# A reordered softmax pass: values weighted on GpSimd, lane numbers in PSUM, constant products on TensorE

## The chip, the cores and the metric

The kernel runs on one core of one Trainium2 chip. The metric is the device time of one execution in microseconds; of several runs the median is given.

## The reference, cut to what matters

A layer of a graph network over 6250 nodes and 200000 edges, of width 128 with 8 heads. Two message passes come first, then attention over the edges. The part that the change touches is the end of that attention:

```python
logits = (q[dst] * k[src]).sum(-1) * scale + (edge_attr @ ew + eb)
amax = jax.ops.segment_max(logits, dst, num_segments=n)
pe = jnp.exp(logits - amax[dst])
ssum = jax.ops.segment_sum(pe, dst, num_segments=n)
w = pe / jnp.clip(ssum[dst], 1e-06)
o = jax.ops.segment_sum(w[:, :, None] * v[src], dst, num_segments=n)
```

The edges are sorted by `dst`.

## The kernel before

The program is a row of passes with a barrier between them: a table of projections, a conv pass over the edges, a node update, all three again, then a table of q, k and v, the logits pass, the maxima of the nodes, the softmax pass and the last node update. The times of the passes lie in this order in the trace.

The edges are handled in supers of 512 (four tiles of 128), 392 of them (`SUPERS`). The nodes are handled in 49 blocks of 128 (`BLOCKS`). A super meets one block, or two where a block's edge falls in it; `span` (L577) loads that range of blocks from a small table on the chip into registers, by a register load on each engine that needs it (L580).

`softmax_pass` (L1436) computes the last three lines of the reference without the division, and the sum of the weights along with the sum of the weighted values. Each engine runs its own program over the supers by the helper `slots` (L85): in turn i, a stage with the lag n handles super i − n. The lags are `MAXIMUM, BELOW, LOAD_V, EXPONENT, WEIGHT, SCATTER = 1, 2, 2, 3, 4, 5` (L1460), and a super has buffers by its number modulo four or two. Engines meet only by semaphores, and each does its own instructions in the order written.

- SyncE loads a super's destinations, spread to all partitions (L1468), and its rows of v (L1473, two turns later).
- ScalarE names, for each block, which edges go to which node: `sm_apart` (L644), then `sm_pick` (L648), two instructions of 128x512. In the same turn, before that, it takes the exponent of the super three turns back (L1520), which writes the last 8 of the 136 columns of `sm_vals`.
- TensorE, in its turn, does first the SCATTER of the super five turns back: for each block it waits for the compare `hot`, for `vals` and for a free bank, then issues four fp32 products of 128x136 (L743, two records each in the trace). After the last block one product of a single column (L749) tells that `vals` is free. Then comes the MAXIMUM of the super one turn back: a product with zeros (L1500), the products with `sm_pick` that fetch each edge's maximum (L663), and a closing product with zeros (L1504), whose end raises `maxima`.
- VectorE, in its turn, does SCATTER first: for each block a compare (L708) that makes `sm_hot` by testing each edge's node against a row of node numbers, and an add (L729) of the sums that TensorE made one pair before. Then BELOW of the super two turns back: it waits for `maxima` and for the exponent of two supers before, adds up the three parts of the maximum (a reduce, L1551) and subtracts it from the logits (L1553). Then WEIGHT of the super four turns back: it multiplies v by the exponents (L1559).
- GpSimd makes the row of node numbers at the start of the pass (6272 numbers, L756) and then has no work; VectorE turns them into fp32 (L759).

The compare of a block writes `hot[r % 2]`. A second block of the same super writes the same buffer, so its compare waits until the products of the first block are done (L707). In TensorE's program the loop of the range and its registers stand ahead of the products (L1490, L1491).

Of the kernel before, what the change touches and what calls it, by code (L numbers as in the profile page):

```python
# [24 lines left out]
F32 = mybir.dt.float32  # L25
# [84 lines left out]
def build(nc, io, out):  # L110
    ctx = ExitStack()
    with ctx:
# [1323 lines left out]
        def softmax_pass():  # L1436

            with ExitStack() as st:
# [6 lines left out]
                def deep(name, shape, dt=F32):  # L1445
# [4 lines left out]
                zeros = b("zeros", [2, TILES * 3 * HEADS], BF16)  # L1450
# [3 lines left out]
                node_row = dst_parts[:, :, :, :].rearrange("p b k c -> p (b k c)")[:, 0:2 * NODES].bitcast(F32).rearrange("p (b n) -> p b n", n=P)  # L1454
                S = edge_sems("sm", ("set", "nodes", "picked", "hot", "sums", "sums_free", "sp_paced",
                                     "act_paced", "maxima", "maxima_used", "below", "weight", "vals", "vals_free"), ("dst_in", "v_in"))
                scatter = Scatter("sm", S, hot, ACC_W, 5)
                MAX = (0, 1)

                MAXIMUM, BELOW, LOAD_V, EXPONENT, WEIGHT, SCATTER = 1, 2, 2, 3, 4, 5  # L1460
                with nc.Block() as block:
# [14 lines left out]
                    @block.gpsimd  # L1476
                    def _(pool):
                        number_nodes(pool, None, node_row, S["nodes"])

                    @block.tensor  # L1480
                    def _(pe):
                        picked, scattered = picks.counters(pe), scatter.counters(pe)
# [5 lines left out]
                        def body(stage):  # L1488
# [40 lines left out]
                    def _(dve):  # L1529
                        scattered, before = scatter.counters(dve), [counter(dve, f"sm_before_{x}", 0) for x in ("block", "bank")]  # L1530
# [6 lines left out]
                        dve.wait_ge(S["sums_free"], 1)  # L1537

                        def body(stage):
# [15 lines left out]
                            if stage(WEIGHT):  # L1555
                                s, r, k = stage(WEIGHT)
                                dve.wait_ge(S["weight"], s + 1)
                                dve.wait_ge(S["v_in"][r], 16 * (k + 1))
# [67 lines left out]
```

## Time and profile before

| | us |
|---|---|
| median of 3 runs | 11444.4 |
| lowest and highest run | 11434.82, 11450.69 |
| the profiled execution | 11432.43 |
| its span, first to last instruction | 11430.6 |

| engine | busy, us | share of the span |
|---|---|---|
| TensorE, products | 7307.1 | 64% |
| TensorE, weight loads | 4702.1 | 41% |
| VectorE | 5571.0 | 49% |
| ScalarE | 4585.7 | 40% |
| GpSimd | 4597.8 | 40% |

The profile is one execution on the chip. Engines are PE (TensorE's products), PEld (its weight loads), DVE (VectorE), ACT (ScalarE), POOL (GpSimd) and SP (SyncE, which here only issues DMAs); a q behind an engine is its queue. L12 is line 12 of the kernel before. A row of the timeline gives the start from the first instruction of the span, the duration, the engine, the line, the operation with what it writes and reads, and in brackets how long the engine had been idle before it and what ended that. The shares are means over all passes, each of which has its own limit, so the rows below are taken from the softmax pass unless they say otherwise. The granted clock of TensorE is given as a share: 1.00 is 2.4 GHz and 0.50 is 1.2 GHz.

### The profile page before, as it was taken

What the parts mean: (1) busy time and instruction counts of PE and PEld (TensorE: products, weight loads), DVE (VectorE), ACT (ScalarE), POOL (GpSimd) and SP (SyncE); (2) the same over time, 40 slices, a digit from 0 to 9 for tenths busy, and PEclk for the clock granted to TensorE, in tenths of its full rate; (3) what the DMA queues carried; (4) which work ended last, traced back from release to release, by engine and by line L of the source; (5) the groups of instructions that cost most, each with busy time, mean ns of one, the idle gap of its engine ahead of it and who ended that gap; (6) DMA issues with size and microseconds to landing.
All of it is one profiled execution on the core that took longest, in us unless ns stands there. A gap on an engine that the chain in (4) does not pass through costs nothing. (4 is left out here: it accounts for less than half of the span.)

```text
span 11430.6 us, 249109 instructions
## 1 busy us (share of the span) xinstructions
PE 7307.1 (64%) x43500; PEld 4702.1 (41%) x43501; DVE 5571.0 (49%) x14407; ACT 4585.7 (40%) x7842; POOL 4597.8 (40%) x4730
## 2 busy tenths in 40 slices
PE   2777777777747777777777444444444444588885
PEld 2444444444434444444444322222222222377664
DVE  5444445444454445454444534433344445566555
ACT  3333333333333333333333234444444555555542
POOL 1555555555515555555555154444444444100000
PEclk8787888887867777888888655555555555555555
DMA  4333333333313333333333154444444444454442
GB/s 138 93 94 93 94 95 94 93 91 89 92 31 93 92 95 95 94 96 94 90 90 92 47 143 136 136 133 133 135 131 127 124 126 124 118 162 150 140 136 87
DMA packets 1002205, 1233.71 MB, mean 108 GB/s; under 512 B 305427, under 2 KB 647422, under 8 KB 1000674
## 3 DMA queue, kind: packets, MB, share of 16 engines
q1 hardware_dynamic: 776358, 718.99, 21.8%
q0 software_dynamic: 225792, 514.10, 16.8%
q8 instruction: 20, 0.33, 0.0%
q14 instruction: 35, 0.29, 0.0%
HBM read 1091.01 MB, written 141.49 MB: 108 GB/s over the span
## 5 line engine op out<-in xcount | busy, mean ns | idle before, releaser
L823 POOL DMA_INDIRECT conv_rows<-src_table,conv_idx x3136 | 3074.8, 980 | 2760.5 <-DMA conv_idx<-in_src_idx 1134.2
L1243 POOL DMA_INDIRECT lg_rows<-kv_table,lg_idx x1568 | 1481.5, 945 | 1882.6 <-issue 1338.7
L663 PE MATMUL ps<-dst_parts,lg_pick 128*128 x5268 | 668.7, 304 | 1728.6 <-ACT lg_pick L648 1445.2
L926 DVE TENSOR_REDUCE conv_var<-conv_sq 128x32 f32<-128x512 f32 x784 | 536.5, 684 | 2287.9 <-ACT conv_sq L887 2002.3
L743 PEld LDWEIGHTS ps<-conv_vals,conv_hot 128*128 128x128 f32 x7024 | 1160.8, 238 | 951.2 <-DVE acc L729 502.7
L887 ACT ACTIVATE conv_sq<-ps 128x512 f32<-128x512 f32 x784 | 468.1, 597 | 2518.2 <-DMA hidden<-in_x_rows 1987.4
L743 PE MATMUL ps<-conv_vals,conv_hot 128*128 128x129 f32 x7024 | 1213.5, 327 | 373.5 <-DVE acc L729 300.4
L663 PEld LDWEIGHTS ps<-dst_parts,lg_pick 128*128 x5268 | 522.4, 133 | 2113.5 <-issue 2081.2
L868 PE MATMUL ps<-conv_y,ident 128*128 128x512 f32 x1568 | 1047.8, 756 | 391.4 <-DVE conv_y L956 364.2
L1391 DVE CUSTOM_DVE_ANT_0 acc<-ps,acc 128x512 f32<-128x512 f32 x976 | 640.9, 689 | 1333.8 <-ACT acc L1306 878.9
L663 PE MATMUL ps<-dst_parts,conv_pick 128*128 x10536 | 960.0, 239 | 404.1 <-issue 377.8
L743 PE MATMUL ps<-sm_vals,sm_hot 128*128 128x136 f32 x3512 | 954.4, 453 | 202.4 <-DVE acc L729 136.4
L648 ACT ACTIVATE conv_pick<-conv_apart,one_col 128x512 f32 x878 | 633.7, 722 | 871.5 <-DMA cols_i<-in_dst_cols 489.7
L847 PE MATMUL ps<-conv_rows,ident_b 128*128 128x512 bf16 x2352 | 778.0, 447 | 283.2 <-issue 275.7
L663 PEld LDWEIGHTS ps<-dst_parts,conv_pick 128*128 x10536 | 710.8, 107 | 600.7 <-issue 529.1
L743 PEld LDWEIGHTS ps<-sm_vals,sm_hot 128*128 128x128 f32 x3512 | 816.0, 330 | 278.5 <-DVE acc L729 212.2
L1306 ACT ACTIVATE acc<-ps,neg_win 128x512 f32<-128x512 f32 x976 | 627.9, 684 | 750.7 <-issue 620.9
L708 DVE TENSOR_TENSOR conv_hot<-conv_node_row,dst_cols 128x512 f32 (+1 forms) x878 | 605.7, 690 | 652.4 <-DMA ranges<-ranges_d 402.6
L644 ACT ACTIVATE conv_apart<-conv_dst,neg_node 128x512 f32<-128x512 f32 x878 | 630.9, 719 | 40.3 <-DMA conv_dst<-dst_rows 20.3
L892 ACT ACTIVATE conv_vals<-ps 128x512 f32<-128x512 f32 x784 | 466.0, 594 | 413.7 <-PE ps L868 222.6
L956 DVE TENSOR_TENSOR conv_y<-conv_y,conv_gamma 128x512 f32<-128x512 f32 x784 | 546.4, 697 | 14.0
L868 PEld LDWEIGHTS ps<-conv_y,ident 128*128 128x128 f32 x1568 | 328.1, 230 | 521.0 <-DVE conv_y L956 466.4
(223 smaller groups left out, 9813.0 us busy)
## 6 DMA issues: line engine op xcount, KB each, us to landing
conv_dst<-dst_rows SPq DMA_DIRECT2D x784, 256.0 KB
acc<-dst_rows SPq DMA_DIRECT2D x392, 256.0 KB
v_edges<-lg_rows SPq DMA_DIRECT2D x392, 256.0 KB
sm_dst<-dst_rows SPq DMA_DIRECT2D x392, 256.0 KB, 3.3
sm_v<-v_edges SPq DMA_DIRECT2D x392, 256.0 KB, 2.6
conv_rows<-src_table,conv_idx POOLq DMA_INDIRECT x3136
conv_ea<-ea_parts SPq DMA_DIRECT2D x784, 36.0 KB
lg_rows<-kv_table,lg_idx POOLq DMA_INDIRECT x1568
```

Source lines behind the costliest of these rows:

```text
L644: act.activation(apart, dst, ACT.Square, bias=neg_node[:, bass.ds(blk, 1)]).then_inc(picks.apart_made, 1)
L648: act.activation(picks.buffer(act, turn), apart, ACT.Relu, bias=one_col[:, 0:1], scale=-1.0).then_inc(picks.made, 1)
L663: last = pe.matmul(to[:, j, :], names, part, start=False, stop=False, skip_group_check=True)
L708: dve.tensor_tensor(hot[:, :, :], node_row[:, bass.ds(blk, 1), :].to_broadcast([P, TILES, P]), dst_cols[:, bass.ds(TILES * s, TILES)].unsq ...
L743: last = pe.matmul(bank(SUMS[g])[:, 0:self.width], self.hot[g][:, j, :], vals[:, j, 0:self.width], start=(j == 0), stop=(j == TILES - 1))
L823: pool.indirect_dma_start(rows[r][:, j, :], None, src_table, bass.IndirectOffsetOnAxis(idx[r][:, j:j + 1], 0)).then_inc(S["rows_in"][r], 16)
L847: last = pe.matmul(bank(MSG[r]).rearrange("p (j c) -> p j c", c=D), ident_b[:, :], rows[r][:, :, p * D:(p + 1) * D], start=(p == 0), stop= ...
L868: pe.matmul(bank(SHIFT[r % 2]).rearrange("p (j c) -> p j c", c=D), ident[:, :], y[r % 2][:, :, :], start=False, stop=True, skip_group_chec ...
L956: dve.tensor_tensor(y[r % 2][:, :, :], y[r % 2][:, :, :], gamma[:, :].unsqueeze(1).to_broadcast([P, TILES, D]), ALU.mult).then_inc(S["gain ...
L1243: pool.indirect_dma_start(rows[r][:, j, :], None, kv_table, bass.IndirectOffsetOnAxis(idx[r][:, j:j + 1], 0)).then_inc(S["rows_in"][r], 16)
L1306: act.activation(far[h], bank(AGAIN[r % 2]), ACT.Square, bias=neg_win[:, bass.ds(w + h, 1)], scale=PEN).then_inc(S["far"], 1)
L1391: dve.tensor_tensor_reduce(masked[h], bank(SPREAD_TO[r % 2]), far[h], 1.0, NEG, ALU.subtract, ALU.max, top[:, h:h + 1]).then_inc(S["top"], 1)
```

## The change

All of it lies in `softmax_pass`. The helper class `Scatter` is no longer used there; its steps are written out, with these differences:

- The multiplication of v by the exponents moves from VectorE to GpSimd, in the same slot (`WEIGHT`, four turns back), with the same semaphores.
- The row of 6272 node numbers is gone. At the start VectorE copies the row 0 to 127 into a PSUM bank (`LANES`) and keeps the first node of each block in a small table (`first`, 49 numbers). The compare takes the edge's node less the block's first node and tests it against that lane row: one `scalar_tensor_tensor` of the same size, with one operand in SBUF, a scalar per partition, and one operand in PSUM.
- TensorE issues two products of the identity with a constant 128x512 bf16 tile for each super (`FILL = 2`), behind the column that frees `vals` and ahead of the super's MAXIMUM. Their result is read by nobody.
- VectorE's turn runs BELOW, then SCATTER; the register load of the super's range stands at its head.
- The compare's wait goes through `hold`, which adds a semaphore increment.

```diff
 pool:
-                        number_nodes(pool, None, node_row, S["nodes"])
+                        pool.iota(first_i[:, :], [[P, BLOCKS]], base=0, channel_multiplier=0).then_inc(S["nodes"], 1)
+                        def body(stage):
+                            if stage(WEIGHT):
+                                s, r, k = stage(WEIGHT)
+                                pool.wait_ge(S["weight"], s + 1)
+                                pool.wait_ge(S["v_in"][r], 16 * (k + 1))
+                                pool.tensor_tensor(vals[r][:, :, 0:D].rearrange("p j (h c) -> p j h c", c=HD),
...
+                                                   ALU.mult).then_inc(S["vals"], 1)
+                        slots(pool, WEIGHT, body)
 pe:
-                                scatter.products(pe, scattered, far, r, vals[r], (S["vals"], s + 1))
+                                enter(pe, scattered)
+                                def products(blk):
...
+                                    pe.wait_ge(S["vals"], s + 1)
+                                    pe.wait_ge(S["hot"], q)
+                                    pe.wait_ge(S["sums_free"], fresh + 1)
+                                    for j in range(TILES):
+                                        last = pe.matmul(bank(SUMS[r % 2])[:, 0:ACC_W], hot[r % 2][:, j, :], vals[r][:, j, :],
+                                                         start=(j == 0), stop=(j == TILES - 1))
+                                    last.then_inc(S["sums"], 1)
+                                    step(pe, scattered)
+                                pairs(pe, far, products)
+                                pe.matmul(bank(SPARE)[:, 0:1], ident_b[:, :], ident_b[:, 0:1], start=True, stop=True).then_inc(S["vals_free"], 1)
+                                for _ in range(FILL):
+                                    pe.matmul(bank(SPARE), ident_b[:, :], constant[:, :], start=True, stop=True)
                             if stage(MAXIMUM):
 dve:
-                        number_nodes(None, dve, node_row, S["nodes"])
+                        dve.tensor_copy(first[:, :], first_i[:, :])
+                        dve.tensor_copy(bank(LANES)[:, 0:P], iota_row[:, :])
+                        dve.memset(constant[:, :], 1.0)
                         def body(stage):
-                            if stage(SCATTER):
-                                s, r, k = stage(SCATTER)
-                                scatter.names(dve, scattered, before, span("dve", s)[0], s, r, node_row)
+                            ends = stage(SCATTER) and span("dve", stage(SCATTER)[0])[0]
                             if stage(BELOW):
...
-                            if stage(WEIGHT):
...
+                            if stage(SCATTER):
+                                s, r, k = stage(SCATTER)
+                                enter(dve, scattered)
+                                def name(blk):
+                                    q = value(dve, scattered[0], 1)
+                                    hold(dve, S["sums"], value(dve, scattered[1], 1), S["dve_paced"])
+                                    dve.scalar_tensor_tensor(hot[r % 2][:, :, :], dst_cols[:, bass.ds(TILES * s, TILES)].unsqueeze(2).to_broadcast([P, TILES, P]),
+                                                             first[:, bass.ds(blk, 1)], lanes, ALU.subtract, ALU.is_equal).then_inc(S["hot"], 1)
+                                    add(q)
...
+                                pairs(dve, ends, name)
```

## Rows read from the trace of the kernel before

**Rows 1.** The page: TensorE's granted clock in 40 slices; one costly group.

```profile
PEclk8787888887867777888888655555555555555555
...
L1391 DVE CUSTOM_DVE_ANT_0 acc<-ps,acc 128x512 f32<-128x512 f32 x976 | 640.9, 689 | 1333.8 <-ACT acc L1306 878.9
```

**Rows 2.** Sums by window: stretch, its us, busy us by engine, clock, DMA.

```profile
10000.00:10100.00 100.00, 89.64 (x484) 74.14 (x484) 64.64 (x159) 53.52 (x96) 0.00 (x0) 0.50 0.56 165
```

**Rows 3.** Tile `sm_vals`: count, ns min/median/max, first and last start, forms.

```profile
L743 PE MATMUL ps<-sm_vals,sm_hot x3512: 279/434/596, 9906.1 to 11303.6; 128*128 128x136 f32 x196
```

**Rows 4.** Waits, 9900 to 11304 us: us in total, times, longest us.

```profile
PE ps L743 <- DVE sm_hot L708: 0.4, 1, 0.4
```

**Rows 5.** Timeline of one turn: start us, us, engine, line, operation.

```profile
10487.81 2.18 PE L743 MATMUL ps<-sm_vals,sm_hot 128*128 128x136 f32 x8 [0.18 <-DVE acc L729]
10488.04 0.26 DVE L1551 TENSOR_REDUCE sm_highest<-ps 128x32 f32<-128x96 f32 x1 [0.43 <-PE ps L1504]
10488.46 0.19 DVE L1553 TENSOR_TENSOR sm_below<-logits,sm_highest 128x32 f32<-128x32 f32 x1 [0.16 <-DVE sm_highest L1551]
10488.57 0.69 DVE L1559 TENSOR_TENSOR sm_vals<-sm_v,sm_vals 128x512 f32<-128x512 f32 x1
...
10489.54 0.69 DVE L708 TENSOR_TENSOR sm_hot<-dst_parts,dst_cols 128x512 f32 x1 [0.28 <-issue]
...
10490.33 0.26 PE L1504 MATMUL ps<-sm_zeros,digit_w 2*128 2x96 bf16 x1
...
10490.65 2.18 PE L743 MATMUL ps<-sm_vals,sm_hot 128*128 128x136 f32 x8
```

**Rows 6.** Timeline at the pass's end, and sums by window of its last products.

```profile
11296.93 0.69 DVE L708 TENSOR_TENSOR sm_hot<-dst_parts,dst_cols 128x512 f32<-128x512 f32 x1 [0.15 <-issue]
...
11297.86 2.18 PE L743 MATMUL ps<-sm_vals,sm_hot 128*128 128x136 f32 x8 [0.38 <-DVE sm_hot L708]
...
11302.74 1.19 PE L743 MATMUL ps<-sm_vals,sm_hot 128*128 128x136 f32 x8 [0.66 <-DVE acc L729]
...
11301.70:11305.00 3.30, 1.57 (x13) 1.21 (x12) 1.20 (x3) 0.00 (x0) 0.00 (x0) 1.00 0.00 0
```

**Rows 7.** Timeline near the pass's start: VectorE waits for the maxima.

```profile
9902.70 0.25 PE L1504 MATMUL ps<-sm_zeros,digit_w 2*128 2x96 bf16 x1 [0.26 <-issue]
...
9902.99 0.26 DVE L1551 TENSOR_REDUCE sm_highest<-ps 128x32 f32<-128x96 f32 x1 [1.18 <-PE ps L1504]
```

**Rows 8.** Line 580, VectorE's register load of a range: ns min/median/max.

```profile
L580 DVEq TENSOR_LOAD <-ranges x1568: 4/305/699, 277.7 to 11301.0; - x196
```

**Rows 9.** Timeline of a super with two blocks.

```profile
10481.54 2.18 PE L743 MATMUL ps<-sm_vals,sm_hot 128*128 128x136 f32 x8 [0.19 <-DVE acc L729]
10483.90 0.69 DVE L708 TENSOR_TENSOR sm_hot<-dst_parts,dst_cols 128x512 f32 x1 [2.55 <-PE ps L743]
...
10484.85 2.18 PE L743 MATMUL ps<-sm_vals,sm_hot 128*128 128x136 f32 x8 [1.13 <-DVE acc L729]
```

**Rows 10.** Conv pass: sums by window, and two timeline rows of 512-column products.

```profile
2003.40:2006.80 3.40, 1.25 (x6) 0.41 (x6) 0.00 (x0) 0.45 (x1) 2.48 (x4) 1.00 0.24 65
2006.80:2010.20 3.40, 1.82 (x13) 1.35 (x13) 0.37 (x1) 1.26 (x4) 0.56 (x1) 0.55 0.23 58
...
2013.60:2017.00 3.40, 3.40 (x13) 2.26 (x12) 3.08 (x8) 1.93 (x3) 2.53 (x3) 0.50 0.50 134
2017.00:2020.40 3.40, 3.40 (x28) 2.45 (x28) 0.44 (x2) 0.00 (x0) 2.21 (x3) 0.95 0.24 65
...
2010.26 0.61 PE L865 MATMUL ps<-conv_beta_rows,conv_ones_b 128*128 128x512 bf16 x1
...
2015.79 1.44 PE L847 MATMUL ps<-conv_rows,ident_b 128*128 128x512 bf16 x3
```

**Rows 11.** Timeline at the pass's start: the row of node numbers.

```profile
9883.70 5.51 POOL L756 IOTA dst_parts<- 128x6272 int32 x1 [61.17 <-POOLq L126]
...
9889.25 3.43 DVE L759 CAST dst_parts<-dst_parts 128x6272 f32<-128x6272 int32 x1 [6.47 <-POOL dst_parts L756]
```

More of the change, by code:

```diff
@@ L1449, in softmax_pass, with counters, enter, step @@
                 apart, picks = b("apart", [P, SUPER]), Picks("sm", b("pick", [P, 2, SUPER], BF16))
-                zeros = b("zeros", [2, TILES * 3 * HEADS], BF16)
+                zeros, constant = b("zeros", [2, TILES * 3 * HEADS], BF16), b("constant", [P, SUPER], BF16)
+                first_i, first = b("first_i", [P, BLOCKS], I32), b("first", [P, BLOCKS])
                 below, highest, vals = b2("below", [P, TILES * HEADS]), b2("highest", [P, TILES * HEADS]), deep("vals", [P, TILES, ACC_W])
                 hot = b2("hot", [P, TILES, P])
-                node_row = dst_parts[:, :, :, :].rearrange("p b k c -> p (b k c)")[:, 0:2 * NODES].bitcast(F32).rearrange("p (b n) -> p b n", n=P)
                 S = edge_sems("sm", ("set", "nodes", "picked", "hot", "sums", "sums_free", "sp_paced",
-                                     "act_paced", "maxima", "maxima_used", "below", "weight", "vals", "vals_free"), ("dst_in", "v_in"))
-                scatter = Scatter("sm", S, hot, ACC_W, 5)
-                MAX = (0, 1)
+                                     "act_paced", "dve_paced", "maxima", "maxima_used", "below", "weight", "vals", "vals_free"), ("dst_in", "v_in"))
+                MAX, LANES, SPARE = (0, 1), 4, 5
+                lanes = bank(LANES)[:, 0:P].unsqueeze(1).to_broadcast([P, TILES, P])
+                def counters(eng):
+                    return [counter(eng, f"sm_{name}", 1) for name in ("scattered", "fresh", "start")]
+                def enter(eng, regs):
+                    reg, fresh, start = regs
+                    eng.reg_mov(fresh, start)
+                    eng.reg_mov(start, reg)
+                def step(eng, regs):
+                    reg, fresh, start = regs
+                    eng.reg_add(reg, reg, 1)
+                    eng.reg_mov(fresh, reg)
+                FILL = 2
                 MAXIMUM, BELOW, LOAD_V, EXPONENT, WEIGHT, SCATTER = 1, 2, 2, 3, 4, 5
@@ L1529, in _ @@
                     def _(dve):
-                        scattered, before = scatter.counters(dve), [counter(dve, f"sm_before_{x}", 0) for x in ("block", "bank")]
+                        scattered, before = counters(dve), [counter(dve, f"sm_before_{x}", 0) for x in ("block", "bank")]
                         dve.sem_inc(picks.used, 2)
-                        number_nodes(None, dve, node_row, S["nodes"])
+                        dve.wait_ge(S["nodes"], 1)
+                        dve.tensor_copy(first[:, :], first_i[:, :])
+                        dve.tensor_copy(bank(LANES)[:, 0:P], iota_row[:, :])
                         dve.memset(vals[0][:, :, :], 0.0)
                         dve.memset(hot[0][:, :, :], 0.0)
+                        dve.memset(constant[:, :], 1.0)
                         dve.memset(zeros[:, :], 0.0).then_inc(S["set"], 1)
@@ L1554, in body @@
                                                   highest[r % 2][:, :].rearrange("p (j h) -> p j h", h=HEADS), ALU.subtract).then_inc(S["below"], 1)
[L1555 to L1562 removed]
+                            if stage(SCATTER):
[7 more added lines that the diff above has]
+                                    add(q)
+                                    dve.reg_mov(before[0], blk)
+                                    dve.reg_mov(before[1], r % 2)
+                                    step(dve, scattered)
+                                pairs(dve, ends, name)
                         slots(dve, SCATTER, body)
@@ L1565, in _ @@
                         dve.wait_ge(S["sums"], q)
-                        scatter.add(dve, q, before)
+                        add(q)
         project("tab1", [w_pair[0][:, 0, :], w_pair[0][:, 1, :]], [b1_row[0], None], src_table, stores=((kept, 16),))
```

15 lines of the change are left out of this document (10 added, 5 removed).

## The prediction

> **What bounds the kernel now.** I read the views in this order. First the page, to place the softmax pass: it fills the last eighth of the span, and the clock row shows TensorE at its lower level, 1.2 GHz, throughout it [rows 1]. The sums by window say the same with numbers: in a stretch of 100 us TensorE is busy for 89.64 us and the granted clock is 0.50 [rows 2]. The tile view gives the counts: 3512 product records, eight to a (super, block) pair, so 439 pairs for 392 supers, which leaves 47 supers with two blocks; first product to last is 11303.6 − 9906.1 = 1397.5 us [rows 3].
>
> Then the waits and the timeline, to see what sets the pace of a turn. VectorE's compare (L708, which makes `sm_hot`) is hardly ever what TensorE waits for: 0.4 us, once [rows 4]. In the timeline the reader should pair the instructions by super. VectorE's turn is compare, add, reduce of the maxima, subtract, weighting. The compare that starts at 10489.54 ends at 10490.23 and serves the products that start at 10490.65; it needed nothing of the maxima products that end TensorE's turn at 10490.33 + 0.26 = 10490.59. TensorE starts products at 10487.81 and 10490.65, every 2.84 us, and the PE works almost without a gap [rows 5]. So TensorE with its own issue work sets the pace, and VectorE is ahead of it.
>
> That the compare comes first in VectorE's turn is what keeps it ahead. The ring around both engines runs over two turns now: compare to products 0.24, products and maxima 2.78, maxima to reduce 0.04, reduce to subtract 0.42, subtract to weighting 0.11, weighting to compare 0.97, compare 0.69, together 5.25 us, or 2.6 us a turn, below 2.84 [rows 5, 6, 7].
>
> **The change, part by part.**
>
> *The reordered turn (the term that decides).* `BELOW` now stands ahead of `SCATTER`. In turn j VectorE waits for the maxima that TensorE issues last in its turn j − 1, reduces and subtracts, and only then makes the compare that TensorE needs first in its turn j. So the ring closes within one turn: products, constant products, maxima, reduce, subtract, compare, products. Queued behind the new wait on VectorE are the compare and the add; TensorE waits for the compare with everything behind it, maxima included. Nothing covers it: neither engine has other work that may go ahead. The turn, at the lower clock:
> - compare's end to first product: 11296.93 + 0.69 = 11297.62 to 11297.86, 0.24 us [rows 6].
> - products to the end of the maxima, from 10487.81 to 10490.59: 2.78 us [rows 5].
> - the constant products, in the middle of that chain: 0.85 us (below).
> - end of the maxima to reduce, where VectorE was really waiting: 9902.70 + 0.25 = 9902.95 to 9902.99, 0.04 us [rows 7].
> - reduce to subtract, start to start: 0.42 us [rows 5].
> - subtract to compare, start to start. No row shows these neighbours. Weighting to compare takes 0.97 us, in which VectorE's queue also loads the super's range, 0.305 us [rows 5, 8]; that load moves ahead of the wait for the maxima and is hidden there. The floor is the subtract itself and one step of issue, 0.19 + 0.16 = 0.35; the ceiling 0.97. I take 0.60, 0.97 less the load and its step, since the remaining steps are the same.
> - the compare: 0.69 us, and so I leave it. It reads its lane row from PSUM; an operation of this size with one operand in PSUM takes 689 ns [rows 1], the old compare 0.69. Half of that is the floor I allow.
>
> Sum 0.24 + 2.78 + 0.85 + 0.04 + 0.42 + 0.60 + 0.69 = 5.62 us for a super of one block. The second block of a super costs today from 10481.54 to 10484.85, 3.31 us, because its compare reuses the buffer and waits for the first block's products [rows 9]; that chain stays.
>
> *The constant products.* Two of 128x512 bf16 a super, between scatter and maxima. Three of that shape in a row took 1.44 us and one alone 0.61 at the lower clock, so each further one (1.44 − 0.61)/2 = 0.42 [rows 10]; two are 0.84, with a load 0.85. At the upper level, 2.4 GHz, I take half, 0.43. Do they raise the clock? In the conv pass it rose after TensorE had been busy for 3.40 of 3.40 us, 512-column products among the work, and fell where only 1.25 of 3.40 were busy [rows 10]; in this pass 90% busy with narrow products did not raise it [rows 2]. Afterwards each turn has an unbroken run of about 3.6 us and then 2 us of nothing: at times a rise, but at the upper level the work halves, the idle part does not, and it falls back. I take 25 of the 392 turns at the upper level.
>
> *Weights on GpSimd.* VectorE loses 392 times 0.69 us [rows 5]. That is work behind the subtract in the old turn; in the new ring it would have followed the add, under TensorE's products, so the gain is nothing here. GpSimd's price: no row has a two-input operation; its iota of 6272 elements takes 5.51 us [rows 11], 0.45 us for 512, the floor, and the ceiling that matters is a turn, 5.6 us, below which it is hidden: the exponent is there a turn and more ahead of the products. The nearest row is VectorE's own multiplication, 0.69 [rows 5]; I take about 1 us, hidden.
>
> *The start.* The iota of 5.51 us and the cast of 3.43 us go [rows 11], two short copies and a memset come: −8 us. The paced wait of the compare adds one semaphore step, inside the 0.60.
>
> *Sum.* 392 × 5.62 = 2203; 47 × 3.31 = 156; together 2359 us for the pass against 1397.5, +961; less 25 × 1.56 for the turns at the upper level (4.06, below), −39; less 8: +914 on the execution's own 11432.4 us, 12,346. The median of the runs, 11444.4, lies 12 us higher, 0.1%: I say 12,350.
>
> **The rivals.**
>
> *The clock stays up (slower, but less).* The turn becomes 0.24 + 1.19 for the products at the upper level [rows 6] + 0.43 + 0.45 for the maxima (0.61 now, half is the floor) + 0.04 + 0.42 + 0.60 + 0.69 = 4.06; the second block 3.31 − 0.99 = 2.32. 392 × 4.06 + 47 × 2.32 = 1701: +303 − 8, 11,730 us. For it: the constant products are wide and come every turn. Against it: about 2 us of a turn of 4 would be busy, and such stretches lost the clock in conv [rows 10]. The Trainium skill (TensorE: Matmul & The Clock Gate, Part 1) says that the throttled clock is the default and activity releases it; by that rule the constant products bring this rival about, 11,730 in place of 12,350. The trace agrees that activity raises it, and shows that 90% busy did not [rows 2].
>
> *Not slower: the ring still fits TensorE's pace.* This decides only if the one-turn ring comes under about 2.9 us. It needs the upper level throughout and reduce, subtract and compare in some 0.7 us where the rows give 1.71. Then the pace of today stays, the 47 second blocks save 1 us each and the start 8: 11432 − 47 − 8 = about 11,380. The compare from PSUM at half its time and the floor of 0.35 give 3.4, still too long. I keep it for a misreading of the order.
>
> *GpSimd holds VectorE up (slower still).* The subtract reads two tensors from SBUF. If it waited for a multiplication of 1 us on GpSimd in every turn, 392 × 1 = +390, 12,740. Against it: the multiplication starts after that turn's subtract and exponent and the next subtract is over 4 us later. The Trainium skill (SBUF — State Buffer, Who interferes with whom) states that a VectorE instruction with two SBUF inputs contends with GpSimd's reads; no run here shows it.
>
> **How the numbers follow.** Forecast (lower clock mostly): 0.68, own range 12,200 to 12,530: the subtract-to-compare bounds are 392 × −0.25 = −98 and 392 × +0.37 = +145 about the sum without clock gains, the low end leaves room for a few dozen more turns at the upper level. Clock up: 0.13. Between the two: 0.08. GpSimd in the way: 0.03. Not slower: 0.08, of which 0.06 faster. Leaving out 2 in 10 would cut the second case off only in part, so the range reaches to it: 11,700 to 12,530. A measurement of this kernel can tell about 0.2% from no change; faster by more 0.06, within 0.02, slower 0.92.
>
> **What would show it.** Right: products of neighbouring supers start about 5.6 us apart; TensorE idles some 2 us before each first product, ended by the compare; the reduce starts right after the maxima; the clock is mostly 0.50 in the pass. Clock rival: granted clock near 1.00 and turns near 4.1 us. Wrong: turns near 3 us, with the compare done well before the products, or a compare far from 0.69 us.

## The result, and the profile after

The changed kernel is slower: 12293.8 us median of 8 runs (12272.6 to 12338.7) against 11441.9 us for the kernel before beside it, a ratio of 1.0746, 95% interval 1.0730 to 1.0761. Forecast were 12,350 us and a range of 11,700 to 12,530; the time lies 56 us, 0.5%, below the forecast.

The profiled execution of the changed kernel took 12329.4 us, 897.0 more than that of before. The first fence holds, of the page, the clock in 40 slices; the second the sums by window over the softmax pass and over 100 us inside it (stretch, its us, busy us of PE, PEld, DVE, ACT and POOL, clock, DMA share, GB/s).

```profile
PEclk8777878877677788887875555555555566666665
```

```profile
9932.00:12200.00 2268.00, 1378.35 (x7199) 919.32 (x7200) 593.81 (x1652) 714.62 (x1256) 411.53 (x390) 0.62 0.30 89
10032.00:10132.00 100.00, 59.48 (x312) 38.88 (x313) 26.74 (x76) 31.78 (x57) 20.09 (x19) 0.64 0.35 97
```

The pass now fills more than seven slices at the end of the clock row, most of them at 6 instead of 5 tenths [rows 1]. Before, TensorE was busy for 89.64 us of 100 at a clock of 0.50 [rows 2]; now it is busy for 59.48 at 0.64. No engine is busy for two thirds of the time: what sets the pace is a ring of waits.

The tile view (count, ns min/median/max, first and last start) gives the length of the pass and the price of each changed instruction:

```profile
L1530 PE MATMUL ps<-sm_vals,sm_hot x3512: 279/434/596, 9931.9 to 12200.2; 128*128 128x136 f32 x196
L1501 POOL TENSOR_TENSOR sm_vals<-sm_v,sm_vals x392: 1056/1057/1061, 9927.2 to 12191.2; 128x512 f32<-128x512 f32 x196
...
L1617 DVE SCALAR_TENSOR_TENSOR sm_hot<-dst_cols,sm_first,ps x439: 746/748/750, 9930.9 to 12198.3; 128x512 f32<-128x512 f32 x147
...
L1607 DVE TENSOR_TENSOR sm_below<-logits,sm_highest x392: 191/193/572, 9925.7 to 12190.6; 128x32 f32<-128x32 f32 x196
```

First product to last is 12200.2 − 9931.9 = 2268.3 us, against 1397.5 [rows 3]: +870.8. The rest of the 897 is in two places. GpSimd's first instruction of the pass starts at 9915.96 (an iota of 49 numbers, 0.18 us) where the old one stood at 9883.70 [rows 11]: the passes ahead of it, which the change doesn't touch, ended 32.3 us later in this execution. From there to the first product it is 15.9 us instead of 22.4, −6.5. Sum: 870.8 + 32.3 − 6.5 = 896.6.

The waits over the pass (engine and line, what it waited for, us in total, times, longest):

```profile
PE ps L1530 <- DVE acc L1593: 886.1, 436, 2.4
PE ps L1530 <- POOL sm_vals L1501: 3.9, 2, 1.9
...
DVE sm_highest L1605 <- PE ps L1549: 1334.4, 388, 3.9
...
DVE sm_hot L1617 <- PE ps L1530: 98.4, 47, 2.5
```

The same label in the kernel before:

```profile
PE ps L743 <- DVE acc L729: 135.3, 269, 1.1
```

TensorE now waits 436 times, 886 us, where it waited 269 times, 135 us, before; and VectorE's reduce waits 388 times for the maxima. The label names the add because that is mostly what ended last before the products, so the 0.4 us under the compare's own label [rows 4] is not what has to be set beside the 886. By the code the first block's products need the compare and only the add of the turn before; in rows 6 the add of the same turn ran from 11297.77 to 11298.07, the products began at 11297.86, 0.24 us behind the compare, and didn't wait for it. So the end of the compare is the better measure: of the 392 supers, 3 began their first products within 0.28 us of it before, and 388 do now. Each engine waits for the other once in nearly every turn.

One turn in the timeline (start, us, engine, line, operation, and the idle time before it with what ended it):

```profile
10505.04 0.19 DVE L1607 TENSOR_TENSOR sm_below<-logits,sm_highest 128x32 f32<-128x32 f32 x1 [0.16 <-DVE sm_highest L1605]
...
10505.70 0.75 DVE L1617 SCALAR_TENSOR_TENSOR sm_hot<-dst_cols,sm_first,ps 128x512 f32<-128x512 f32 x1 [0.47 <-issue]
10505.83 1.06 POOL L1501 TENSOR_TENSOR sm_vals<-sm_v,sm_vals 128x512 f32<-128x512 f32 x1 [3.73 <-ACT sm_vals L1565]
...
10506.69 2.17 PE L1530 MATMUL ps<-sm_vals,sm_hot 128*128 128x136 f32 x8 [2.19 <-DVE acc L1593]
...
10508.66 0.21 PE L1536 MATMUL ps<-ident_b 128*128 128x1 bf16 x1
...
10508.73 1.01 PE L1539 MATMUL ps<-sm_constant,ident_b 128*128 128x512 bf16 x2
...
10509.68 0.21 PE L1545 MATMUL ps<-sm_zeros,digit_w 2*128 2x96 bf16 x1
...
10510.01 0.21 PE L1549 MATMUL ps<-sm_zeros,digit_w 2*128 2x96 bf16 x1
10510.26 0.26 DVE L1605 TENSOR_REDUCE sm_highest<-ps 128x32 f32<-128x96 f32 x1 [3.60 <-PE ps L1549]
...
10510.68 0.19 DVE L1607 TENSOR_TENSOR sm_below<-logits,sm_highest 128x32 f32<-128x32 f32 x1 [0.16 <-DVE sm_highest L1605]
...
10511.34 0.75 DVE L1617 SCALAR_TENSOR_TENSOR sm_hot<-dst_cols,sm_first,ps 128x512 f32<-128x512 f32 x1 [0.47 <-issue]
...
10512.33 0.85 PE L1530 MATMUL ps<-sm_vals,sm_hot 128*128 128x136 f32 x5 [2.10 <-DVE acc L1593]
```

Read it as a ring, from products to products: 10506.69 to the end of the maxima at 10510.22 is 3.53 us; then 0.04 to the reduce, 0.42 to the subtract, 0.66 to the compare, 0.75 for the compare, 0.24 to the next products at 10512.33. Sum 5.64 us, where a turn took 2.84 [rows 5]. TensorE is idle for 2.1 us of it. (The last row ends where the view ends, not with the last of its eight products.) Over the pass, from a super of one block to the next, the products start 5.38 us apart in the mean and 5.69 in the median, against 3.17 and 2.96 before.

The clock of the same stretch, in short windows (columns as above):

```profile
10500.00:10503.40 3.40, 1.61 (x11) 1.19 (x11) 1.15 (x3) 1.47 (x3) 1.06 (x1) 0.91 0.25 82
10503.40:10506.80 3.40, 1.21 (x9) 0.49 (x7) 1.41 (x4) 1.67 (x3) 0.97 (x1) 0.50 0.30 108
10506.80:10510.20 3.40, 3.40 (x17) 2.31 (x17) 0.00 (x0) 0.00 (x0) 0.09 (x1) 0.59 0.36 118
10510.20:10513.60 3.40, 1.30 (x9) 1.25 (x9) 1.41 (x4) 1.44 (x2) 0.00 (x0) 0.92 0.00 0
10513.60:10517.00 3.40, 1.73 (x11) 0.56 (x8) 0.94 (x3) 0.95 (x2) 0.05 (x1) 0.50 0.01 5
```

It rises at the end of the stretch in which TensorE was busy throughout, and much of the time at the upper level falls on the idle part that comes next (1.30 us busy at 0.92); then it is back at 0.50. With two levels, a mean of 0.62 over the pass means that 0.12 / 0.50 = 24% of its time is at the upper one.

### The profile page after: what moved, and what is told of

It reads as the page before. It is cut to its first block and busy times, and to the rows that moved or that the text cites. A ratio compares the mean times of both kernels' runs of the same rounds, so it can differ in the third digit from the quotient of the medians.

```text
span 12327.3 us, 251695 instructions
## 1 busy us (share of the span) xinstructions
PE 7497.8 (61%) x44284; PEld 4638.5 (38%) x44285; DVE 5325.5 (43%) x14017; ACT 4583.0 (37%) x7842; POOL 5009.1 (41%) x5122
## 5 line engine op out<-in xcount | busy, mean ns | idle before, releaser
L1530 PE MATMUL ps<-sm_vals,sm_hot 128*128 128x136 f32 x3512 | 816.0, 401 | 889.9 <-DVE acc L1593 886.1
L1501 POOL TENSOR_TENSOR sm_vals<-sm_v,sm_vals 128x512 f32<-128x512 f32 x392 | 414.6, 1058 | 1861.5 <-ACT sm_vals L1565 1861.5
L1530 PEld LDWEIGHTS ps<-sm_vals,sm_hot 128*128 128x128 f32 x3512 | 688.2, 282 | 962.0 <-DVE acc L1593 961.6
L648 ACT ACTIVATE sm_pick<-sm_apart,one_col 128x512 f32 x439 | 316.6, 721 | 1328.0 <-PE ps L663 1316.5
L1605 DVE TENSOR_REDUCE sm_highest<-ps 128x32 f32<-128x96 f32 x392 | 101.0, 258 | 1337.2 <-PE ps L1549 1337.1
```

The costliest lines, as they stand in the source:

```text
L648: act.activation(picks.buffer(act, turn), apart, ACT.Relu, bias=one_col[:, 0:1], scale=-1.0).then_inc(picks.made, 1)
L1530: last = pe.matmul(bank(SUMS[r % 2])[:, 0:ACC_W], hot[r % 2][:, j, :], vals[r][:, j, :], start=(j == 0), stop=(j == TILES - 1))
```

## The experiments

Theory: the reordered turn closes a ring of one turn, and that is the loss; the weighting on GpSimd makes nothing; the constant products cost their time in the ring and give back a part of it through the clock. Rivals: the constant products, GpSimd, or the compare with its PSUM operand are the loss; or the clock can be held up with more of them. Each ratio is to the kernel before on the same chip; one chip had the first four kernels below, another the next four, a third the last four (before: 11466.5, 11529.0 and 11436.8 us). Pass means first product to last, in the one profiled execution of each kernel, so a difference of a few us between two passes may be nothing.

**old_turn**: the changed kernel with VectorE's old order.

```diff
-                            if stage(BELOW):
...
                             if stage(SCATTER):
...
                                 pairs(dve, ends, name)
+                            if stage(BELOW):
...
```

> The changed kernel with one step undone: VectorE's turn runs the compare and the add first and the reduce and the subtract after them, as before the change; GpSimd's weighting, the lane row in PSUM and the constant products stay. Theory (the ring that closes in one turn): with the ring over two turns again TensorE no longer waits for the compare, the wait of the products for VectorE falls from some 900 us to under 200, and the time falls by most of the 852 us, to between 11,300 and 11,720; where in it depends on the clock (turns of about 3.0 us at the upper level, 3.7 to 3.9 at the lower). Rival (weighting on GpSimd makes the turn long): above 12,100.

Measured: 11409.8 us, ratio 0.9955 (0.9939 to 0.9971), pass 11272.1 − 9913.4 = 1358.7 us. The order alone decides the sign, and this version beats both kernels, that of before by 0.45%. Its pass by window, TensorE's largest wait, four rows of its timeline, and the register load of the range in TensorE's queue from 10505.5 to 10511 (count, ns min/median/max, first and last start):

```profile
9914.00:11272.00 1358.00, 972.38 (x7199) 683.30 (x7199) 620.89 (x1652) 715.23 (x1257) 412.49 (x390) 0.94 0.48 149
```

```profile
PE ps L1530 <- issue: 209.2, 215, 1.8
```

```profile
10503.49 1.06 POOL L1501 TENSOR_TENSOR sm_vals<-sm_v,sm_vals 128x512 f32<-128x512 f32 x1 [1.51 <-ACT sm_vals L1565]
...
10504.11 0.48 DVE L1622 TENSOR_TENSOR sm_below<-logits,sm_highest 128x32 f32<-128x32 f32 x1 [0.15 <-DVE sm_highest L1620]
...
10507.83 1.19 PE L1530 MATMUL ps<-sm_vals,sm_hot 128*128 128x136 f32 x8 [0.82 <-issue]
...
10510.75 1.19 PE L1530 MATMUL ps<-sm_vals,sm_hot 128*128 128x136 f32 x8 [0.79 <-issue]
```

```profile
L580 PEldq TENSOR_LOAD <-ranges x2: 303/306/308, 10506.6 to 10509.6; - x2
```

The clock is up (0.94), the products take 1.19 us instead of 2.18, and yet a turn still lasts 10510.75 − 10507.83 = 2.92 us: TensorE now idles 0.8 us before the products for nothing that the waits show but its own issue work. Its queue has work all that time: the register load of the next range starts at 10509.6, takes 0.30 us, and register operations follow it up to the products at 10510.75. In 317 of the 344 turns of one block the records of TensorE's queue leave no gap of 0.2 us from the start of a super's products to the next super's; before it was 339 of 344, and in the changed kernel it is 1. So these turns are as long as the queue's own instructions at either clock: 3.16 us in the mean here and 3.17 before, 2.96 in the median of both. That is why nearly twice the clock shortens the pass by 39 us only. Nearly all of it, 36 us, is in the 47 supers with a second block, whose second compare waits for the first block's products: such a super takes 5.75 us instead of 6.52, near the 1 us each that the forecast's rival *Not slower* had for them.

**turn_alone**: the kernel before with nothing but the new order, the register load of the range at the turn's head included.

```diff
-                            if stage(SCATTER):
-                                s, r, k = stage(SCATTER)
-                                scatter.names(dve, scattered, before, span("dve", s)[0], s, r, node_row)
+                            ends = stage(SCATTER) and span("dve", stage(SCATTER)[0])[0]
                             if stage(BELOW):
...
+                            if stage(SCATTER):
+                                s, r, k = stage(SCATTER)
+                                scatter.names(dve, scattered, before, ends, s, r, node_row)
```

> The kernel before with one step of the change alone: VectorE reduces and subtracts ahead of the compare, and the register load of the range stands at the head of its turn; weighting stays on VectorE behind the compare and the add, the node numbers stay in SBUF, no constant products. Theory (one-turn ring): a turn of 0.24 + 2.78 + 0.04 + 0.42 + 0.60 + 0.69 = 4.77 us at the lower clock, 392 x 4.77 + 47 x 3.31 = 2025 us for the pass against 1397, about 12,070. Rival (the order does nothing by itself; GpSimd or the constant products make the time): 11,400 to 11,500.

Measured: 12094.1 us, ratio 1.0545 (1.0527 to 1.0562), pass 11967.2 − 9944.6 = 2022.6 us. The pass by window, and one turn of its timeline (the last row ends with the view):

```profile
9944.60:11967.20 2022.60, 1192.01 (x6419) 984.37 (x6420) 839.53 (x2043) 714.83 (x1256) 0.00 (x0) 0.50 0.32 100
```

```profile
10505.63 2.18 PE L743 MATMUL ps<-sm_vals,sm_hot 128*128 128x136 f32 x8 [2.04 <-DVE acc L729]
...
10507.60 0.21 PE L749 MATMUL ps<-ident_b 128*128 128x1 bf16 x1
...
10507.74 0.26 PE L1500 MATMUL ps<-sm_zeros,digit_w 2*128 2x96 bf16 x1
...
10508.14 0.26 PE L1504 MATMUL ps<-sm_zeros,digit_w 2*128 2x96 bf16 x1
...
10508.44 0.26 DVE L1549 TENSOR_REDUCE sm_highest<-ps 128x32 f32<-128x96 f32 x1 [2.07 <-PE ps L1504]
10508.85 0.19 DVE L1551 TENSOR_TENSOR sm_below<-logits,sm_highest 128x32 f32<-128x32 f32 x1 [0.16 <-DVE sm_highest L1549]
10509.42 0.69 DVE L708 TENSOR_TENSOR sm_hot<-dst_parts,dst_cols 128x512 f32 x1 [0.37 <-issue]
...
10510.35 1.95 PE L743 MATMUL ps<-sm_vals,sm_hot 128*128 128x136 f32 x7 [1.95 <-DVE acc L729]
```

This is the forecast's ring without the constant products, term by term: 2.77 (forecast 2.78), 0.04 (0.04), 0.41 (0.42), 0.57 (0.60), 0.69 (0.69), 0.24 (0.24), together 4.72 us. The order by itself accounts for 2022.6 − 1397.5 = 625 of the 871 us.

**no_constants**: the changed kernel without the constant products.

```diff
-                FILL = 2
+                FILL = 0
```

> The changed kernel without the constant products (FILL = 0). Theory (one-turn ring, the products lie in it): the ring loses 0.95 us a turn at the lower clock, but the quarter of the time at the upper level goes too; a turn of about 4.85 us at 0.50, 392 x 4.85 + 47 x 3.4 = 2060 us for the pass against 2268, about 12,085. Rival (the constant products are the cost): near 11,450. Rival (they pay for themselves by the clock): above 12,294.

Measured: 12147.4 us, ratio 1.0601 (1.0582 to 1.0620), pass 12000.2 − 9916.7 = 2083.5 us. By window, and the step from the subtract to the compare in its timeline:

```profile
9917.00:12000.00 2083.00, 1192.56 (x6418) 985.24 (x6418) 593.16 (x1652) 714.49 (x1256) 411.38 (x389) 0.50 0.32 97
```

```profile
10508.26 0.19 DVE L1607 TENSOR_TENSOR sm_below<-logits,sm_highest 128x32 f32<-128x32 f32 x1 [0.16 <-DVE sm_highest L1605]
10508.92 0.75 DVE L1617 SCALAR_TENSOR_TENSOR sm_hot<-dst_cols,sm_first,ps 128x512 f32<-128x512 f32 x1 [0.47 <-issue]
```

The clock stays at 0.50 without them, as everywhere in the pass before. Against turn_alone it is 61 us longer: the compare is 0.75 instead of 0.69 us (439 × 0.06 = 26), and subtract to compare takes 0.66 instead of 0.57 (392 × 0.09 = 35), where the compare's paced wait now stands: its semaphore step (L82) is the one record that VectorE's queue has there beyond those of turn_alone. The constant products cost 2268.3 − 2083.5 = 185 us net. Taken in this order, the 871 us are 625 for the order, 61 for the new compare and its wait with the weighting on GpSimd, 185 for the constant products.

**constants_last**: the changed kernel with the constant products behind the maxima.

```diff
-                                for _ in range(FILL):
-                                    pe.matmul(bank(SPARE), ident_b[:, :], constant[:, :], start=True, stop=True)
...
                                           skip_group_check=True).then_inc(S["maxima"], 1)
+                            if stage(SCATTER):
+                                for _ in range(FILL):
+                                    pe.matmul(bank(SPARE), ident_b[:, :], constant[:, :], start=True, stop=True)
```

> The changed kernel with its two constant products moved behind the maxima of the same turn, where TensorE waits for the compare. Theory (one-turn ring): they leave the ring and run inside the wait; a turn of 4.85 us at the lower clock and about 3.7 at the upper, so with the clock of the changed kernel (0.62) about 4.5, 392 x 4.5 + 47 x 3.1 = 1910 us against 2268, about 11,940. Rival (constant products cost the same wherever they stand): 12,294 as the changed kernel.

Measured: 12030.4 us, ratio 1.0497 (1.0480 to 1.0515), pass 11900.1 − 9919.3 = 1980.8 us, some 70 us more than expected.

```profile
9920.00:11900.00 1980.00, 1425.94 (x7198) 931.97 (x7197) 601.81 (x1652) 714.08 (x1256) 411.43 (x389) 0.60 0.33 102
```

Behind the maxima the constant products run while VectorE reduces, subtracts and compares, so the ring doesn't wait for them; what they do through the clock is left: 1980.8 − 2083.5 = −103 us. The clock came to 0.60, near the 0.62 that the expectation took, but the expectation let that share of the turns run wholly at the upper level and put the gain at 2083.5 − 1910 = 174 us. TensorE's busy time is 1425.94 us, where no_constants' 1192.56 and 345 for the constant products at the lower clock (worked out below) make 1538: the clock shortened TensorE's work by some 112 us, and the pass shows nearly that. Even without its cost in the ring the clock doesn't make good for the order.

**weights_back**: the changed kernel with the multiplication of v on VectorE again, behind the add.

```diff
-                        slots(pool, WEIGHT, body)
...
                                 pairs(dve, ends, name)
+                            if stage(WEIGHT):
...
+                                dve.tensor_tensor(vals[r][:, :, 0:D].rearrange("p j (h c) -> p j h c", c=HD),
...
```

> The changed kernel with one step undone: VectorE multiplies v by the exponents again, behind the add of its turn, and GpSimd has no work after its iota. Theory (one-turn ring): 0.69 us more on VectorE lies under TensorE's products, where VectorE waits some 3 us a turn for the maxima; no change, a ratio to the kernel before of 1.070 to 1.080 (the changed kernel: 1.0746). Rival (weighting on GpSimd makes part of the time): below 1.06.

Measured: 12388.9 us, ratio 1.0750 (1.0717 to 1.0784); the changed kernel has 1.0746. Pass 12242.8 − 9978.6 = 2264.2 us against 2268.3. The weighting on GpSimd makes no difference: VectorE's work behind the add lies under TensorE's products.

**more_constants**: four constant products instead of two.

```diff
-                FILL = 2
+                FILL = 4
```

> The changed kernel with four constant products a super in place of two. In the ring they cost 0.95 us more a turn at the lower clock and 0.43 at the upper. Theory with the clock as in the changed kernel (0.62 in the pass): about 0.75 us a turn, 392 x 0.75 = +295 us, a ratio of 1.100. If more constant products bring the clock up for good: turns of 4.7 us, 392 x 4.7 + 47 x 2.4 = 1955 us against 2268, a ratio near 1.047.

Measured: 12757.0 us, ratio 1.1062 (1.1025 to 1.1098), pass 12647.3 − 9982.6 = 2664.7 us.

```profile
9983.00:12647.00 2664.00, 1753.54 (x7881) 1114.12 (x7980) 593.99 (x1652) 714.35 (x1256) 411.42 (x389) 0.57 0.26 76
```

Two further products a super make the pass 396 us longer, 1.0 us a super, and the clock lower (0.57, not 0.62). Four of them don't hold the clock up in this ring either: each turn still ends in VectorE's two microseconds.

**old_turn_no_constants**: old_turn without the constant products (`FILL = 0` in old_turn).

> VectorE's turn in the old order and no constant products; GpSimd's weighting and the lane row stay. Theory: the ring spans two turns and TensorE's own pace is that of the kernel before, at a granted clock of 0.50; a ratio of 0.995 to 1.004, so 0 to 1% slower than the old order with constant products (0.9955), which ran at a clock of 0.94. Rival (the constant products only cost, also under the old order): a ratio under 0.990.

Measured: 11529.0 us, ratio 0.9999 (0.9977 to 1.0020), pass 11399.7 − 10000.3 = 1399.4 us.

```profile
10001.00:11399.00 1398.00, 1188.39 (x6411) 981.17 (x6411) 618.01 (x1652) 715.23 (x1257) 411.80 (x390) 0.50 0.48 145
```

With the old order and without the constant products everything else of the change is worth nothing, 1399.4 against 1397.5 us. The 41 us of old_turn come from the constant products, by the clock.

**row_in_sbuf**: the changed kernel with the old compare, which takes the row of node numbers from SBUF; the iota and the cast that make the row come back too.

```diff
-                                    dve.scalar_tensor_tensor(hot[r % 2][:, :, :], dst_cols[:, bass.ds(TILES * s, TILES)].unsqueeze(2).to_broadcast([P, TILES, P]),
-                                                             first[:, bass.ds(blk, 1)], lanes, ALU.subtract, ALU.is_equal).then_inc(S["hot"], 1)
+                                    dve.tensor_tensor(hot[r % 2][:, :, :], node_row[:, bass.ds(blk, 1), :].to_broadcast([P, TILES, P]),
+                                                      dst_cols[:, bass.ds(TILES * s, TILES)].unsqueeze(2).to_broadcast([P, TILES, P]),
+                                                      ALU.is_equal).then_inc(S["hot"], 1)
...
```

> The changed kernel with the node numbers back in SBUF: the compare is the old one with two operands in SBUF (the iota of 6272 numbers and its cast at the start are back too). Theory (one-turn ring, the compare's own duration counts): 439 x (0.69 - 0.75) = -26 us and +8 at the start, a ratio of 1.073. Rival (GpSimd's multiplication, which starts 0.1 to 0.25 us after the compare does, and a VectorE instruction with two operands in SBUF hold each other up): a compare or a multiplication of 1.3 us and more in the trace; if it is the compare, 439 x 0.4 to 439 x 1.0 = 175 to 440 us, a ratio of 1.088 to 1.112.

Measured: 12382.1 us, ratio 1.0746 (1.0712 to 1.0780), pass 12208.9 − 9958.8 = 2250.1 us, 18 less than the changed kernel's. Two rows of its tile view, and a compare with the multiplication that meets it:

```profile
L1615 DVE TENSOR_TENSOR sm_hot<-dst_parts,dst_cols x439: 691/693/1595, 9957.0 to 12207.1; 128x512 f32 x142, 128x512 f32<-128x512 f32 x5
...
L1501 POOL TENSOR_TENSOR sm_vals<-sm_v,sm_vals x392: 1056/1417/1613, 9952.8 to 12198.7; 128x512 f32<-128x512 f32 x196
```

```profile
10502.77 0.69 DVE L1615 TENSOR_TENSOR sm_hot<-dst_parts,dst_cols 128x512 f32 x1 [0.46 <-issue]
10502.96 1.42 POOL L1501 TENSOR_TENSOR sm_vals<-sm_v,sm_vals 128x512 f32<-128x512 f32 x1 [3.59 <-ACT sm_vals L1565]
```

With two operands in SBUF the compare gets in GpSimd's way: the multiplication that starts 0.19 us behind it takes 1.42 instead of 1.06 us. Here that costs nothing, as TensorE waits for the compare, which started first.

**constants_alone**: the kernel before with two constant products a super and nothing else.

```diff
                                 scatter.products(pe, scattered, far, r, vals[r], (S["vals"], s + 1))
+                                for _ in range(2):
+                                    pe.matmul(bank(5), ident_b[:, :], constant[:, :], start=True, stop=True)
...
```

> The kernel before with the two constant products alone, each super's pair behind its scattering products, where VectorE's old order leaves TensorE ahead of its wait. Theory: under the old order TensorE waits for little, so the added columns raise the share of the pass at the upper clock (0.50 before) and the pass gets shorter than 1397.5 us by the 40 us that old_turn shows over old_turn_no_constants: ratio 0.994 to 0.998. Rival: the gain needs the GpSimd weighting or the row in PSUM as well; then the constants cost their own 0.85 us on some of the 439 supers and the ratio is 1.000 to 1.03.

Measured: 11393.7 us, ratio 0.9966 (0.9953 to 0.9978), pass 11268.7 − 9913.4 = 1355.3 us.

```profile
9914.00:11268.00 1354.00, 978.24 (x7193) 687.84 (x7193) 823.96 (x2042) 714.88 (x1257) 0.00 (x0) 0.94 0.49 149
```

The whole gain of old_turn is in these two products: the pass is 42 us shorter than before, the clock 0.94. What they cost in the ring of one turn they don't cost here, where the array's work at the upper clock fits under the queue's own.

**old_turn_constants_last**: old_turn with the constant products behind the maxima (the edit of constants_last).

> old_turn with the constant products behind the maxima's products instead of ahead of them. Theory: in the old order nothing waits for the maxima on a ring that TensorE closes, so their place makes nothing: pass 1359 us as in old_turn, ratio 0.993 to 0.998. Rival: they sit on a path in the old order too; then the pass gets shorter by up to 439 x 0.4 us = 180 us, ratio 0.98.

Measured: 11403.6 us, ratio 0.9971 (0.9959 to 0.9983), pass 11267.3 − 9911.0 = 1356.3 us against 1358.7. Their place matters in the ring of one turn only.

**old_turn_weights_back**: old_turn with the multiplication on VectorE, behind the subtract as before.

> old_turn with the values weighted on VectorE again. Theory: VectorE has 0.69 us more per block, but is no longer held by GpSimd in its subtract (1.09 at most there, 0.19 without); TensorE's own pace sets the turn, so the pass stays within 15 us of 1359: ratio 0.994 to 0.998. Rival: at the upper clock TensorE's turn is short enough that VectorE sets it; then the GpSimd weighting is worth something: 439 x 0.1 to 0.4 us, ratio 1.000 to 1.011.

Measured: 11406.9 us, ratio 0.9974 (0.9963 to 0.9985), pass 11277.7 − 9913.6 = 1364.1 us against 1358.7. GpSimd's weighting is worth 5 us in the pass at most, within what the totals can tell from nothing.

**old_turn_row_in_sbuf**: old_turn with the compare of before (the edit of row_in_sbuf).

> old_turn with the lane row taken from SBUF by the compare as in the kernel before. Theory: the compare (0.69 us instead of 0.75) and GpSimd's multiply (1.06) get in each other's way where they meet, 1.4 to 1.6 us for one of the two, on VectorE's path in this order; where TensorE's pace still covers it the ratio is 0.994 to 0.999. Rival: VectorE becomes the bound with a compare of up to 1.6 us: 439 x 0.3 to 0.8 us, ratio 1.007 to 1.03.

Measured: 11426.8 us, ratio 0.9988 (0.9976 to 1.0000), pass 11306.7 − 9926.6 = 1380.1 us, 21 more than old_turn's. Its compare in the tile view, and one with the multiplication ahead of it:

```profile
L1603 DVE TENSOR_TENSOR sm_hot<-dst_parts,dst_cols x439: 691/1105/1596, 9924.8 to 11304.9; 128x512 f32 x142, 128x512 f32<-128x512 f32 x5
```

```profile
10505.91 1.06 POOL L1501 TENSOR_TENSOR sm_vals<-sm_v,sm_vals 128x512 f32<-128x512 f32 x1 [1.78 <-ACT sm_vals L1565]
10506.29 1.22 DVE L1603 TENSOR_TENSOR sm_hot<-dst_parts,dst_cols 128x512 f32 x1 [0.89 <-PE ps L1530]
```

In the old order the compare mostly starts behind the multiplication and is the one that is held: 1.105 us in the median, not 0.69. That takes back half of what the clock gives. So the row in PSUM is worth these 21 us just where the values are weighted on GpSimd; with the weighting on VectorE and the row in SBUF, as in constants_alone, neither is needed.

## Why the prediction was right, point by point

The mechanism was the forecast's first: TensorE idles 2.1 us before each first product, turns of one block have a median of 5.69 us (forecast 5.62), the clock is mostly at its lower level, and old_turn and turn_alone show from both sides that the order makes it. That the turn shown took 5.64 is partly chance: the clock rose within it, and the 69 turns wholly at the lower clock have a median of 5.81. Three of its terms had another size:

- *Compare.* 0.748 us, forecast 0.69. The row that it was taken from, an operation of that size with an operand in PSUM [rows 1], was near, and half of it as a floor was needlessly far. 439 × 0.06 = +26 us.
- *Subtract to compare.* 0.66, forecast 0.60 between bounds of 0.35 and 0.97. Without the paced wait it is 0.57 (turn_alone), so the load of the range was rightly taken off and the semaphore step, put inside the 0.60, comes on top. 392 × 0.06 = +24 us.
- *Clock.* 25 of 392 turns at the upper level were forecast, −39 us. With all at the lower level the pass would be no_constants' 2083.5 us and 392 times what the constant products add. That is, from the single column at 10508.66 to the zeros at 10509.68, 1.02 us, less the 0.14 that this step takes in turn_alone (10507.60 and 10507.74): 0.88, forecast 0.85; 345 us. The sum is 2428; measured are 2268, so the clock gave back 160 us, four times the forecast's 39 and as much as 103 turns of 1.56 us. TensorE's busy time says the same: 1192.56 in no_constants and 345 more make 1538, and it is 1378.35, 159 less. The upper level held for 24% of the time, some 540 us, so by this estimate most of it fell on idle time. This was the term furthest off, and its sign helped: +26 and +24 for VectorE, +12 for the constant products and −121 for the clock make −59 us; measured are −52, 2268.3 against the forecast's 2359 − 39 = 2320, so 7 us stay without a place. That the time came within 0.5% of the forecast is therefore luck in part: errors of some 60 us up and 120 us down.

One reading of the forecast was too strong: the 0.4 us of [rows 4] are not all that TensorE waited for VectorE. Under the add's label it was 135.3 us, 53 of them in front of the 47 second blocks. That the compare was ahead of most first products holds all the same (3 of 392 began within 0.28 us of its end).

The other steps: the start −6.5 us, forecast −8. GpSimd's multiplication 1.057 us, forecast about 1, and hidden: TensorE waited for it twice, 3.9 us in all. No gain from taking it off VectorE, as weights_back shows. The median's difference (852 us) is 45 below the profiled executions' (897), of which 32 are the earlier passes of the one execution; a sum made on one execution can't be better than that.

The rivals. *The clock stays up*: its turn of 4.06 us didn't come about: nine in ten turns of one block took 4.7 us or more, and more_constants shows that twice the products don't bring it about. The windows show a rise behind a stretch in which TensorE was busy for 3.40 us of 3.40, and the upper level then falls into the idle part of the turn. That activity releases the clock is the rule of the Trainium skill (TensorE: Matmul & The Clock Gate, Part 1), and these windows agree with it. *Not slower*: its price, 11,380 us with the second blocks 1 us shorter each, is 52 us under the execution it was made on, and old_turn and constants_alone, which have the old order, lie 57 and 43 us under the kernel before on their chips: it was the right sum for another change. *GpSimd holds VectorE up*: not here, the subtract's median is 0.193 us and only its longest 0.572. Under the old order it happens: in old_turn the subtract that starts at 10504.11, in the middle of a multiplication, ends at 10504.59, with it (10503.49 + 1.06 = 10504.55). That is what the Trainium skill (SBUF — State Buffer, Who interferes with whom) states of a VectorE instruction with two inputs in SBUF beside GpSimd's reads; the runs agree, with the compare of row_in_sbuf and old_turn_row_in_sbuf too, whose longest take 1.6 instead of 0.69 us.

One thing stays open. The trace shows that the instructions of TensorE's queue fill the turns of one block under the old order; no run took any of them away, so what a shorter queue would be worth at the upper clock is not shown.

## What to carry to other kernels

When two engines feed each other by semaphores, count over how many turns the ring closes: moving the step that waits ahead of the step that the other engine needs first made it one turn instead of two and cost 625 us, whatever else was gained. Work added only to raise the clock belongs where no ring waits for it, and it pays only where the products set the length of a turn: here in the supers with a second block. A busy share of 90% doesn't tell that they do: at nearly twice the clock a turn of one block took as long as before, because the engine's queue was just as full. Try such parts one by one: two lines of this change are worth −0.3% alone, its new order alone +5.5%, and the weighting on GpSimd nothing.

## What the runs showed of the hardware that was not expected

- Two 128x512 bf16 products a super took the clock of the pass from 0.50 to 0.94 under the old order (old_turn_no_constants and old_turn, before and constants_alone), where TensorE, 89.64 us of 100 busy with narrower products, had stayed at 0.50 [rows 2].
- The same two products in a ring that leaves TensorE idle for 2 us a turn gave 0.62, four gave 0.57.
- GpSimd's multiplication and a VectorE operation with two SBUF operands hold each other up by their order: the one that starts second is longer (multiplication 1.057 to 1.417 in the median of row_in_sbuf, compare 0.69 to 1.105 in the median of old_turn_row_in_sbuf). A compare with one of its tensors in PSUM took 746 to 750 ns beside the same multiplications.
- Turns of one block had a median of 2.96 us at a clock of 0.50 (before) and at 0.94 (old_turn), with TensorE's queue free of gaps of 0.2 us in 339 and 317 of 344 of them: its register load, register operations and branches filled the turn, not the products.
